# Chunked attention inside a macaron block: scores from stacked high and low parts in one single-pass matmul for two heads

## The chip, the cores and the metric

The kernel runs on one core of a Trainium2 chip. The metric is the device time in microseconds (us) of one launch; three runs of the kernel before gave 2193.93, 2199.20 and 2204.51, a median of 2199.2. In the profile PE is TensorE (PEld its weight loads), DVE is VectorE, ACT is ScalarE, POOL is GpSimd, and SP is the engine that issues most of the DMAs.

## The reference

```python
x = x + 0.5 * ffn(layernorm(x))          # 16 experts, top-k routing, and a shared one
x = x + attention(layernorm(x))
x = x + 0.5 * ffn(layernorm(x))

# attention: x is 4096 x 256, 16 heads of 16, chunks of 128 tokens (32 chunks)
q, k, v = proj(wq, bq), proj(wk, bk), proj(wv, bv)
s_intra = einsum('bhctd,bhcsd->bhcts', q, k) * scale
intra = einsum('bhcts,bhcsd->bhctd', softmax(s_intra), v)
k_means, v_means = k.mean(axis=3), v.mean(axis=3)
s_inter = where(causal, einsum('bhctd,bhjd->bhctj', q, k_means) * scale, -inf)
inter = einsum('bhctj,bhjd->bhctd', softmax(s_inter), v_means)
return (intra + inter).reshape(B, S, E) @ wo.T + bo
```

Everything is float32. Each head has only 16 channels, so a contraction over one head fills 16 of the 128 rows of TensorE's array.

## The kernel before

The program has three stages in a row: the first feed-forward layer, the attention, the second feed-forward layer. Only the attention is edited in its work. It runs over 8 blocks `b` of 512 tokens, and each block over 4 chunks `j` of 128 tokens; `n = 4 * b + j` counts the 32 chunks, and `s` is the parity of the block. Every engine has its own instruction list, written out by hand, and the engines meet by semaphores. A chunk's list on each engine has the work of the chunk (its probabilities, its heads, its output, and the scores of the next chunk `n + 1`) and up to four or five places `piece(k)`, where work for the next block is slipped in. Which piece stands in which chunk `j` sets the order of the work.

The work of one chunk on TensorE is: `turn` (transposes of the probabilities, four times four), `inter_turn`, `heads_turn` of the chunk before, `inter_products`, `products` (four times), `inter_scores`, `output` of the chunk before, and `scores` of the next chunk (four pieces `i`, four heads each). VectorE takes each piece of scores through a row maximum and a subtraction (`scores(n, i)`), ScalarE through the exponential. There are two PSUM banks for scores, so TensorE's piece `i` waits until VectorE has subtracted piece `i - 2`. Four more banks (`turn0` to `turn3`) hold all other results in turn; `take` makes TensorE wait until the bank's last reader is done.

For the next block the pieces do: `x_turn`, `x_high`, `x_low` (transposed input, split into a high and a low part, so that a product of float32 accuracy is made of three single-pass matmuls, `split3`), `project` (q and k, two column groups `g` each), `values`, `key_means` and `value_means`, and on VectorE `statistics`, `scale` and `norm` for the block after that.

The scores of four heads are one plain float32 matmul of 128 rows by 512 columns: the stationary side is `Q` (128 channels of one column group), and the moving side is `KE`, in which GpSimd has put each head's keys beside zeros for the rows of the other heads:

```python
pe.matmul(S[i % 2][:], Q[s][:, g, j * P:(j + 1) * P],
          KE[:, g, j, h:h + 4, :].rearrange("p h k -> p (h k)"), start=True, stop=True
          ).then_inc(sem["s_mm"], 1)
```

`KE` is made by `keys(b, j)` on GpSimd, in chunks `j = 2` and `j = 3` of the block before. The sums of x over a chunk, from which the means of k and v come, are made on GpSimd by halving (`x_sums`).

## Time and profile before

| | us |
|---|---|
| median of 3 runs | 2199.2 |
| the profiled execution, its own time | 2196.18 |
| its span, first to last instruction | 2194.0 |
| attention, about | 831 to 1362 |
| one full block of four chunks in it, undisturbed | 61.7 to 62.2 |
| last block (no pieces) | 49.2 |
| busy over the whole span: PE / DVE / ACT / POOL | 92% / 68% / 38% / 28% |

The shares of the whole span mix three stages. The attention takes about a quarter of it, and the change has to be read from the rows of that quarter alone. Times in a timeline are start and length of merged records. The next start on the same engine, rather than the length, tells what an operation costs in a row of others, since the length of a matmul contains the time until its result is out.

### The profile page before, as it was taken

The page shows a single profiled execution, that of the slowest core. Times are in us where ns is not written, and L with a number is a line of the kernel's source. Part 1 is how long each engine was busy: PE and PEld are TensorE (multiplying, and loading weights), DVE is VectorE, ACT ScalarE, POOL GpSimd, SP SyncE. Part 2 cuts the span into 40 slices and gives each one's busy share as a digit, 9 for nine tenths or more (in the row PEclk, how much of TensorE's full clock was granted, in tenths as well). Part 3 has the DMA queues.
Part 4 walks back from the last instruction along what each step waited for, and adds up shares of the span by engine and source line. Part 5 has one row for each costly group of instructions (what it writes and reads, how often), then busy time and mean ns, then how long its engine had stood idle before and what let it go on. Part 6 is the DMA issues. An engine that isn't in the chain of part 4 may idle for free. (4 is left out here: it accounts for less than half of the span.)

```text
span 2194.0 us, 36855 instructions
## 1 busy us (share of the span) xinstructions
PE 2026.9 (92%) x12628; PEld 1736.7 (79%) x12628; DVE 1489.6 (68%) x3016; ACT 836.6 (38%) x1434; POOL 620.1 (28%) x477
## 2 busy tenths in 40 slices
PE   5998899999999985999999997699799999999996
PEld 4887788888888873777777786587688888888886
DVE  6774677777777744677777775777377777676763
ACT  6333333333333322445545443623233333333331
POOL 0001032323242325544444440000122323232322
PEclk9999899999999996999999998799999999999998
DMA  8312354544454421000000000822244444444441
GB/s 257 73 23 45 112 125 109 123 108 123 109 122 109 121 35 57 1 20 20 20 21 20 1 11 20 261 51 30 51 124 119 113 119 113 118 113 118 113 118 20
DMA packets 107212, 184.61 MB, mean 84 GB/s; under 512 B 18976, under 2 KB 68704, under 8 KB 106848
## 3 DMA queue, kind: packets, MB, share of 16 engines
q1 hardware_dynamic: 74080, 140.19, 21.5%
q0 software_dynamic: 33024, 43.01, 11.5%
q8 instruction: 64, 1.05, 0.2%
q14 instruction: 44, 0.36, 0.0%
HBM read 144.89 MB, written 46.66 MB: 87 GB/s over the span
## 5 line engine op out<-in xcount | busy, mean ns | idle before, releaser
L115 PEld LDWEIGHTS f_e_o<-f_w_part,f_e_h_part 128*128 128x128 f32 x3072 | 406.0, 190 | 30.1 <-DVE f_e_h_part L384 9.2
L115 PE MATMUL f_e_o<-f_w_part,f_e_h_part 128*128 128x256 f32 x3072 | 414.5, 285 | 7.9 <-DVE f_e_h_part L384 7.9
L115 PE MATMUL f_e_g<-f_xth,f_w_part 128*128 128x512 f32 x1024 | 372.5, 405 | 21.3 <-PEq L141 21.3
L361 ACT ACTIVATE f_e_gelu<-f_e_g 128x512 f32<-128x512 f32 x256 | 154.0, 602 | 615.0 <-PE f_e_g L115 615.0
L115 PE MATMUL f_e_u<-f_xth,f_w_part 128*128 128x512 f32 x1024 | 361.0, 393 | 0.0
L368 DVE TENSOR_TENSOR f_e_h<-f_e_gelu,f_e_u 128x512 f32<-128x512 f32 x256 | 175.2, 684 | 258.8 <-ACT f_e_gelu L361 169.5
L994 DVE TENSOR_TENSOR f_w_part<-f_w_raw,f_w_part 128x768 fp32r<-128x768 f32 x248 | 236.3, 953 | 71.3 <-ACT f_w_part L953 71.3
L115 PEld LDWEIGHTS f_e_g<-f_xth,f_w_part 128*128 128x128 f32 x1024 | 194.5, 190 | 58.4 <-issue 21.6
L115 PEld LDWEIGHTS f_e_u<-f_xth,f_w_part 128*128 128x128 f32 x1024 | 193.1, 189 | 44.0
L953 ACT ACTIVATE f_w_part<-f_w_raw 128x768 fp32r<-128x768 f32 x248 | 209.4, 844 | 27.3 <-DMA f_w_raw<-in_expert_w 27.0
L115 PE MATMUL f_e_g<-f_xtl,f_w_part 128*128 128x512 f32 x512 | 203.5, 398 | 0.0
L115 PE MATMUL f_e_u<-f_xtl,f_w_part 128*128 128x512 f32 x512 | 200.4, 391 | 0.0
L914 POOL DMA_INDIRECT f_gathered<-table,f_index x120 | 124.0, 1033 | 265.9 <-DVE f_index L326 237.4
L924 POOL DMA_INDIRECT out<-f_e_out,f_index x60 | 106.2, 1770 | 276.3 <-ACT f_e_out L966 262.6
L924 POOL DMA_INDIRECT x_after_ffn<-f_e_out,f_index x60 | 105.7, 1762 | 276.9 <-ACT f_e_out L966 245.1
L384 DVE TENSOR_TENSOR f_e_h_part<-f_e_h,f_e_h_part 128x512 fp32r<-128x512 f32 x256 | 177.3, 693 | 8.8
L1634 PE MATMUL at_scores<-at_k_by_head,at_q 128*128 128x512 f32 x256 | 140.5, 631 | 0.8 <-DVE at_probs L1454 0.8
L1302 ACT ACTIVATE at_probs_t<-at_turn 128x512 f32<-128x512 f32 x128 | 76.1, 595 | 148.3 <-PE at_turn L1649 147.5
L1673 PEld LDWEIGHTS at_heads_ps<-at_v,at_probs_t 128*128 128x128 f32 x1024 | 128.4, 196 | 4.8 <-issue 4.8
L1673 PE MATMUL at_heads_ps<-at_v,at_probs_t 128*128 128x17 f32 x1024 | 128.3, 258 | 0.0
L1232 POOL TENSOR_TENSOR at_k_by_head<-at_k,const_own_head 128x1024 f32<-128x1024 f32 x64 | 121.7, 1934 | 0.8 <-ACT at_k L1319 0.8
L1450 DVE TENSOR_REDUCE at_max<-at_scores 128x4 f32<-128x512 f32 x128 | 87.9, 687 | 49.4 <-PE at_scores L1634 49.0
(207 smaller groups left out, 3317.2 us busy)
## 6 DMA issues: line engine op xcount, KB each, us to landing
f_w_raw<-in_expert_w SPq DMA_DIRECT2D x248, 384.0 KB, 3.1
table<-f_p_xn SPq DMA_DIRECT2D x16, 512.0 KB, 4.8
f_p_x<-in_x SPq DMA_DIRECT2D x8, 512.0 KB, 5.4
x_after_ffn<-f_s_y POOLq DMA_DIRECT2D x8, 512.0 KB, 6.1
at_x<-x_after_ffn SPq DMA_DIRECT2D x8, 512.0 KB, 4.6
x_after_attention<-at_y SPq DMA_DIRECT2D x8, 512.0 KB, 3.1
f_p_x<-x_after_attention SPq DMA_DIRECT2D x8, 512.0 KB, 4.6
out<-f_s_y POOLq DMA_DIRECT2D x8, 512.0 KB, 6.0
```

Source lines behind the costliest of these rows:

```text
L115: ins = pe.matmul(out, lhs[a], rhs[b], start=first and n == 0, stop=last and n == 2, skip_group_check=True)
L361: self.nc.scalar.activation(self.GEL[u % 2][:], self.GP[u % 2][:], ACT.Gelu).then_inc(self.gelu_done, 1)
L368: dve.tensor_tensor(self.HF[u % 2][:], self.GEL[u % 2][:], self.UP[u % 2][:], ALU.mult).then_inc(self.hf_ready, 1)
L384: engine.tensor_tensor(self.HP[u % 2][1][:], self.HF[u % 2][:], self.HP[u % 2][0][:].bitcast(F32), ALU.subtract).then_inc(self.ready, 1)
L914: pool.indirect_dma_start(XG[q][:, t, :], None, table, bass.IndirectOffsetOnAxis(IDX[q][:, t:t + 1], 0)).then_inc(gathered[q], 16)
L924: pool.indirect_dma_start(acc, bass.IndirectOffsetOnAxis(IDX[q][:, t:t + 1], 0), EO[q][:, t, :], None, compute_op=ALU.add).then_inc(scatte ...
L953: nc.scalar.activation(W[0][:, place(u), :], WR[:, u % RAW, :], ACT.Copy).then_inc(w_hi, 1)
L994: dve.tensor_tensor(W[1][:, place(u), :], WR[:, u % RAW, :], W[0][:, place(u), :].bitcast(F32), ALU.subtract).then_inc(w_lo, 1)
L1232: pool.tensor_tensor(KE[:, g, j], KF[:, g, j * P:(j + 1) * P].unsqueeze(1).broadcast_to([P, GH, P]), con["own_head"].unsqueeze(2).broadcas ...
L1450: dve.tensor_reduce(MX[:, i, :], s4, AX_X, ALU.max).then_inc(sem["max_ready"], 1)
L1634: pe.matmul(S[i % 2][:], Q[s][:, g, j * P:(j + 1) * P], KE[:, g, j, h:h + 4, :].rearrange("p h k -> p (h k)"), start=True, stop=True).then ...
L1673: ins = pe.matmul(OB[:, h * (HD + 1):(h + 1) * (HD + 1)], PT[i % 2][:, q * P:(q + 1) * P], V[s][:, j, h, :], start=True, stop=True)
```

## The change

1. The scores become single-pass matmuls. q and k are each split into a high and a low part. For a pair of heads, 96 contraction rows hold three terms of 32 rows (two heads of 16): q is stacked as high, low, high, and k as high, high, low. The keys of the two heads of a pair stand in different columns (`a`) with zeros in the other head's rows, so that one matmul of 128 by 256 gives the scores of two heads. Each piece `i` has now two such matmuls in place of one float32 matmul of 512 columns.
2. The stacks are built by DMA. The parts are stored to DRAM (`q_rows`, `k_rows`, 8 DMAs of 256 KB for a block) and loaded back onto other partitions: 3 DMAs of 512 KB for q (32 partitions each) and 24 DMAs of 64 KB for k (16 partitions each; 6 for each chunk `j`). All are issued by SP, in the order of its list.
3. GpSimd's `keys` and `x_sums` are gone. VectorE gets a reduction for the sums of x (`x_low`), and the low parts of q and k (`queries_low`, `keys_low`). ScalarE gets one more activation for each group of q.
4. The pieces are moved: q and k are projected in `j = 0`, means and values in `j = 1`, the norm in `j = 2`, and the transpose and split of x for the block after the next stand in `j = 3`.
5. Before the first chunk, the low parts of the weights are made on VectorE instead of GpSimd, GpSimd zeroes the key stack, and the input of the second block is loaded earlier.
6. Two semaphores of the feed-forward layers are now shared by both layers and never cleared, as three others were already.

```diff
-            def scores(n, j, s, i):
+            def scores(n, b, j, s, i):
 
                 at_least(pe, sem["sub_ready"], 4 * n + i - 1)
-                g, h = i // 2, 4 * (i % 2)
-
-                pe.wait_ge(sem["ke_ready"], DC * n + g + 1)
-                pe.matmul(S[i % 2][:], Q[s][:, g, j * P:(j + 1) * P],
-                          KE[:, g, j, h:h + 4, :].rearrange("p h k -> p (h k)"), start=True, stop=True
-                          ).then_inc(sem["s_mm"], 1)
+                if i == 0:
+                    if j == 0:
+                        pe.wait_ge(sem["q_loaded"], 16 * TERMS * (b + 1))
+                    pe.wait_ge(k_loaded[j], 16 * 2 * TERMS * (b + 1))
+                for k in range(2):
+                    p = 2 * i + k
+                    ins = pe.matmul(S[i % 2][:, k * 2 * P:(k + 1) * 2 * P], QE[s][0:STACK, p, j * P:(j + 1) * P],
+                                    KB[0:STACK, j, p].rearrange("r a k -> r (a k)"), start=True, stop=True)
+                ins.then_inc(sem["s_mm"], 1)
...
+            def store(b):
+                at_least(sp, sem["q_loaded"], 16 * TERMS * b)
+                sp.wait_ge(sem["q_lo"], DC * (b + 1))
+                for k in range(2):
+                    for g in range(DC):
+                        sp.dma_start(q_rows[k, g * P:(g + 1) * P, :], QP[k][:, g, :].bitcast(F32)).then_inc(sem["q_stored"], 16)
+                for j in range(TPB):
+                    at_least(sp, k_loaded[j], 16 * 2 * TERMS * b)
+                sp.wait_ge(sem["k_lo"], DC * (b + 1))
+                for k in range(2):
+                    for g in range(DC):
+                        sp.dma_start(k_rows[k, g * P:(g + 1) * P, :], KP[k][:, g, :].bitcast(F32)).then_inc(sem["k_stored"], 16)
 
+            def load(b):
+                sp.wait_ge(sem["q_stored"], 16 * 2 * DC * (b + 1))
+                at_least(sp, sem["s_mm"], 4 * TPB * (b - 1))
+                for t in range(TERMS):
+                    sp.dma_start(QE[b % 2][2 * HD * t:2 * HD * (t + 1)].bitcast(F32),
+                                 q_parts[Q_KIND[t]].rearrange("p r x -> r p x")).then_inc(sem["q_loaded"], 16)
+                sp.wait_ge(sem["k_stored"], 16 * 2 * DC * (b + 1))
+                if b == 0:
+                    sp.wait_ge(sem["k_zeroed"], 1)
+                for j in range(TPB):
+                    at_least(sp, sem["s_mm"], 4 * (TPB * (b - 1) + j + 1))
+                    for t in range(TERMS):
+                        for a in range(2):
+                            r = HD * a
+                            sp.dma_start(KB[2 * HD * t + r:2 * HD * t + r + HD, j, :, a, :].bitcast(F32),
+                                         k_parts[K_KIND[t]][:, r:r + HD, j * P:(j + 1) * P].rearrange("p r x -> r p x")
+                                         ).then_inc(k_loaded[j], 16)
...
             def x_low(b, c):
                 t = TB[turn_bank(PIECES[X_PIECES[c]])]
                 dve.wait_ge(sem["x_hi"], DC * b + c + 1)
+                dve.tensor_reduce(XM[:, c, :], t[:].rearrange("p (t k) -> p t k", k=P), AX_X,
+                                  ALU.add).then_inc(sem["x_sums"], 1)
                 dve.tensor_tensor(XT[1][:, c, :], t[:], XT[0][:, c, :].bitcast(F32),
                                   ALU.subtract).then_inc(sem["x_lo"], 1)
...
+            def queries_low(b, s, g):
+                dve.wait_ge(sem["q_hi"], DC * b + g + 1)
+                dve.tensor_tensor(QP[1][:, g, :], Q[s][:, g, :], QP[0][:, g, :].bitcast(F32),
+                                  ALU.subtract).then_inc(sem["q_lo"], 1)
+
+            def keys_low(b, g):
+                dve.wait_ge(sem["k_hi"], DC * b + g + 1)
+                dve.scalar_tensor_tensor(KP[1][:, g, :], TB[turn_bank(PIECES[2 + g])][:], BC[:, 1, g:g + 1],
+                                         KP[0][:, g, :].bitcast(F32), ALU.add, ALU.subtract).then_inc(sem["k_lo"], 1)
...
                 def piece(k):
                     if final:
                         return
-                    if j == 0 and k in X_PIECES:
-                        x_low(b + 1, X_PIECES.index(k))
-                    if j == 1 and k == 1:
+                    if j == 0 and k == 1:
                         x_means(b + 1)
-                    if j == 1 and k == 2:
+                    if j == 0 and k in (2, 3):
+                        queries_low(b + 1, 1 - s, k - 2)
+                    if j == 0 and k == 4:
+                        for g in range(DC):
+                            keys_low(b + 1, g)
+                    if j == 1 and k == 0:
                         key_means(b + 1)
-                    if j == 1 and k == 3:
+                    if j == 1 and k == 1:
                         value_means(b + 1)
-                    if j == 2 and k >= 2:
-                        values(b + 1, 1 - s, k - 2)
+                    if j == 1 and k in (3, 4):
+                        values(b + 1, 1 - s, k - 3)
+                    if j == 3 and k in (2, 3) and not last:
+                        x_low(b + 2, k - 2)
```

`piece(4)` is new: it stands on VectorE behind the last piece of scores of a chunk, while `piece(2)` and `piece(3)` stand ahead of it.

On TensorE, at the border of two chunks, before the change: the end of the chunk `j = 1` and the start of `j = 2` in a block. `at_turn` is the four turning banks, `[waits ...]` the semaphores that a row waits for.

```order
L1681 MATMUL at_turn<-const_ident,at_heads 128x128 [waits at_vb_ready,at_heads_ready]
L1681 MATMUL at_turn<-const_ident,at_heads 128x128
L115 MATMUL at_turn<-at_xt_part,at_w_part 128x512 [waits at_kt_ready,at_x_lo]
L115 MATMUL at_turn<-at_xt_part,at_w_part 128x512 x5
L1649 MATMUL at_turn<-const_ident,at_probs 128x128 [waits at_pt_ready,at_exp_ready]
```

Now, at the border of `j = 0` and `j = 1`, after the last of the four projections:

```order
L115 MATMUL at_turn<-at_xt_part,at_w_part 128x512 [waits at_q_hi,at_x_lo]
L115 MATMUL at_turn<-at_xt_part,at_w_part 128x512 x5
L1688 MATMUL at_scores<-at_k_stack,at_q_stack 128x256 [waits at_sub_ready]
L1688 MATMUL at_scores<-at_k_stack,at_q_stack 128x256
L1703 MATMUL at_turn<-const_ident,at_probs 128x128 [waits at_pt_ready,at_exp_ready]
L1703 MATMUL at_turn<-const_ident,at_probs 128x128 x3
L1710 MATMUL at_turn<-const_ident,at_inter_probs 128x128 [waits at_pt_ready,at_iexp_ready]
L1710 MATMUL at_turn<-const_ident,at_inter_probs 128x128 x3
L1735 MATMUL at_turn<-const_ident,at_heads 128x128 [waits at_k_lo,at_heads_ready]
L1735 MATMUL at_turn<-const_ident,at_heads 128x128
```

The transpose of the heads waited for the bank of the value means, which VectorE reads well ahead of the chunk's end. It now waits for the bank of the last key projection, which VectorE reads (`k_lo`) behind the chunk's last scores.

On VectorE, after the change: the end of `j = 3` and the start of `j = 0` of the next block, with the split of x.

```order
L1433 TENSOR_REDUCE at_x_sum<-at_turn 128x4 [waits at_x_hi]
L1435 TENSOR_TENSOR at_xt_part<-at_turn,at_xt_part 128x512
L1433 TENSOR_REDUCE at_x_sum<-at_turn 128x4 [waits at_x_hi]
L1435 TENSOR_TENSOR at_xt_part<-at_turn,at_xt_part 128x512
L1484 TENSOR_REDUCE at_max<-at_scores 128x4 [waits at_s_mm]
L1488 TENSOR_TENSOR at_probs<-at_scores,at_max 128x512 [waits at_pt_mm,at_max_ready]
L1523 TENSOR_TENSOR at_heads_t<-at_turn,at_heads_t 128x256 [waits at_ot_hi]
```

And on TensorE at the same place:

```order
L1735 MATMUL at_turn<-const_ident,at_heads 128x128 [waits at_x_lo,at_heads_ready]
L1735 MATMUL at_turn<-const_ident,at_heads 128x128
L115 MATMUL at_turn<-at_xt_part,at_w_part 128x512 [waits at_x_lo]
L115 MATMUL at_turn<-at_xt_part,at_w_part 128x512 x5
L1703 MATMUL at_turn<-const_ident,at_probs 128x128 [waits at_pt_ready,at_exp_ready]
L1703 MATMUL at_turn<-const_ident,at_probs 128x128 x3
```

The split of x stood in `j = 0`, and the first projection in `j = 1`, a whole chunk later. Now the two stand on either side of one border: the first projection is near the head of `j = 0`, and its last input is among the last things that VectorE does in `j = 3`.

## Rows read from the trace of the kernel before

**Rows 1.** Costliest groups of the page: busy, mean ns.

```profile
L384 DVE TENSOR_TENSOR f_e_h_part<-f_e_h,f_e_h_part 128x512 fp32r<-128x512 f32 x256 | 177.3, 693 | 8.8
```

**Rows 2.** Windows: an undisturbed block, and the last block; columns named in the first line.

```profile
core 0: us, PE busy (x) PEld busy (x) DVE busy (x) ACT busy (x) POOL busy (x), PEclk, DMA share, GB/s
1047.27:1109.42 62.15, 59.53 (x391) 48.69 (x390) 46.66 (x98) 30.65 (x53) 29.50 (x25) 1.00 0.06 18
1312.97:1362.16 49.19, 46.30 (x314) 37.82 (x312) 32.64 (x64) 22.51 (x42) 7.54 (x6) 0.97 0.03 12
```

**Rows 3.** Timeline of PE: start and length of `inter_turn`, once in a chunk.

```profile
1047.27 0.60 PE L1656 MATMUL at_turn<-const_ident,at_inter_probs 128*128 128x128 f32 x4
1059.58 0.60 PE L1656 MATMUL at_turn<-const_ident,at_inter_probs 128*128 128x128 f32 x4
...
1075.09 0.60 PE L1656 MATMUL at_turn<-const_ident,at_inter_probs 128*128 128x128 f32 x4
...
1109.42 0.60 PE L1656 MATMUL at_turn<-const_ident,at_inter_probs 128*128 128x128 f32 x4
```

**Rows 4.** Timeline of PE: single operations and the start of the next.

```profile
1058.20 1.10 PE L1634 MATMUL at_scores<-at_k_by_head,at_q 128*128 128x512 f32 x2
1059.14 0.60 PE L1649 MATMUL at_turn<-const_ident,at_probs 128*128 128x128 f32 x4
...
1067.28 1.13 PE L1641 MATMUL at_inter_ps<-at_k_means_by_head,at_q 128*128 128x256 f32 x4 [1.64 <-DVE at_inter_heads L1474]
...
1082.58 1.75 PE L115 MATMUL at_turn<-at_xt_part,at_w_part 128*128 128x512 f32 x6
1084.16 0.88 PE L115 MATMUL at_turn<-at_w_part,at_heads_t 128*128 128x256 f32 x6
1084.88 1.02 PE L1634 MATMUL at_scores<-at_k_by_head,at_q 128*128 128x512 f32 x2
...
1106.62 1.67 PE L115 MATMUL at_turn<-at_w_part,at_xt_part 128*128 128x256 f32 x12
1108.12 1.02 PE L1634 MATMUL at_scores<-at_k_by_head,at_q 128*128 128x512 f32 x2
```

**Rows 5.** Groups with shapes apart, 896 to 1316 us: busy, mean ns.

```profile
L1485 DVE TENSOR_TENSOR at_heads<-at_heads,at_inter_heads 128x256 f32<-128x256 f32 x27 | 19.6, 726 | 0.9
...
L1232 POOL TENSOR_TENSOR at_k_by_head<-at_k,const_own_head 128x1024 f32<-128x1024 f32 x56 | 106.7, 1938 | 0.0
```

**Rows 6.** Timeline of DVE: scores, norm, a dense chunk, statistics.

```profile
837.86 0.16 DVE L193 TENSOR_TENSOR at_rstd<-at_rstd,at_vareps 128x4 f32<-128x4 f32 x1
...
1060.75 0.68 DVE L1450 TENSOR_REDUCE at_max<-at_scores 128x4 f32<-128x512 f32 x1
...
1062.07 0.17 DVE L191 RECIPROCAL at_rstd<-at_std 128x4 f32<-128x4 f32 x1
...
1062.64 1.82 DVE L193 TENSOR_TENSOR at_rstd<-at_rstd,at_vareps 128x4 f32<-128x4 f32 x1
...
1066.19 0.42 DVE L1489 TENSOR_TENSOR at_heads_t<-at_turn,at_heads_t 128x256 fp32r<-128x256 f32 x1
...
1077.18 0.41 DVE L1489 TENSOR_TENSOR at_heads_t<-at_turn,at_heads_t 128x256 fp32r<-128x256 f32 x1
...
1110.55 1.40 DVE L173 BATCH_NORM_STATS2 at_stats<-at_x 128x6 f32<-128x256 f32 x4
...
1112.60 0.42 DVE L1489 TENSOR_TENSOR at_heads_t<-at_turn,at_heads_t 128x256 fp32r<-128x256 f32 x1
```

**Rows 7.** DMA issues: size of each, median us from issue to landing; one issue's length.

```profile
x_after_attention<-at_y SPq DMA_DIRECT2D x8, 512.0 KB, 3.1
...
f_w_raw<-in_shared_w SPq DMA_DIRECT2D x2, 1536.0 KB, 8.8
f_w_raw<-in_expert_w SPq DMA_DIRECT2D x2, 1536.0 KB, 12.7
...
1362.19 0.36 SPq L1202 DMA_DIRECT2D x_after_attention<-at_y  x1
```

**Rows 8.** Timeline of PE: the first scores of the attention.

```profile
859.38 1.88 PE L1634 MATMUL at_scores<-at_k_by_head,at_q 128*128 128x512 f32 x4
```

More of the change, by code:

```diff
@@ L1088, in __init__ @@
         self.SLOT = m.sb("slot", [P, E, NT], BF16)
-        self.seeded, self.added = m.sem("seeded"), [m.sem(f"added{s}") for s in range(2)]
+        self.seeded, self.added = m.sem("seeded"), dma_sems[3:5]
         self.COL = m.sb("column", [P, E, NT], BF16)
@@ L1109, in wait_gathered, with wait_added @@
         engine.wait_ge(self.gathered[q], 16 * TPB * (count + self.layer * E // 2))
+    def wait_added(self, engine, s, count):
+        if not (isinstance(count, int) and count <= 0):
+            engine.wait_ge(self.added[s], 16 * (count + self.layer * NB // 2))
     def wait_scattered(self, engine, experts):
@@ L1135, in turn_bank, with attention @@
     return use % 4
[L1138 removed]
+def attention(nc, name, con, x_in, out, w_in, bias_in, row_bias_in, q_rows, k_rows):
     with ExitStack() as ctx:
@@ new lines, in _ @@
+            store(0)
+            load(0)
+            for b in range(NB + 1):
+                if b:
+                    sp.wait_ge(sem["y_ready"], TPB * b)
+                    sp.dma_start(out_v[:, (b - 1) * TPB:b * TPB, :], Y[(b - 1) % 2][:]).then_inc(stored[(b - 1) % 2], 16)
+                if b + 2 < NB:
+                    sp.wait_ge(nm.xn_ready, TPB * (b + 1))
+                    sp.wait_ge(sem["xb_ready"], b + 1)
+                    sp.dma_start(X[b % 2][:], x_v[:, (b + 2) * TPB:(b + 3) * TPB, :]).then_inc(x_loaded[b % 2], 16)
+                if b + 1 < NB:
+                    store(b + 1)
+                    load(b + 1)
@@ L1348, in piece @@
                         return
[L1349 to L1354 removed]
+                    if j == 0:
+                        if k < 2:
+                            queries(b + 1, 1 - s, k)
+                        else:
+                            keys_high(b + 1, k - 2)
+                    if j == 3 and k in X_PIECES and not last:
+                        x_high(b + 2, X_PIECES.index(k))
                 evacuate(n, 0)
@@ L1364, in chunk @@
                 evacuate(n, 1)
-                if j == 3 and not last:
+                if j == 2 and not last:
                     nm.root(act, b + 2, s)
@@ L1391, in _ @@
             for g in range(DC):
-                keys(0, g)
+                keys_high(0, g)
+            for c in range(DC):
+                x_high(1, c)
             for i in range(3):
@@ L1537, in chunk @@
                     scores(n + 1, 3)
+                piece(4)
+                if j == 1 and not last:
+                    statistics(i + 1, b + 2, s)
                 if j == 2 and not last:
-                    statistics(i + 1, b + 2, s)
-                if j == 3 and not last:
                     nm.scale(dve, b + 2, s)
-                if j == 3 and not last:
+                if j == 2 and not last:
                     for t in range(TPB):
@@ L1556, in _ @@
                 norm(0, 0, t)
+            for k in range(4):
+                dve.wait_ge(sem["w_hi"], k + 1)
+                dve.tensor_tensor(W[1][:, k], WR[:, k], W[0][:, k].bitcast(F32), ALU.subtract).then_inc(sem["w_lo"], 1)
             for c in range(DC):
@@ L1691, in output, with chunk @@
                 ins.then_inc(sem["y_mm"], 1)
-            def chunk(n, j, s, b, final, start):
+            def chunk(n, j, s, b, final, start, last):
                 nxt = not (final and j == TPB - 1)
                 nj, ns = (j + 1) % TPB, (1 - s if j == TPB - 1 else s)
+                nb = b + 1 if j == TPB - 1 else b
                 def piece(k):
@@ L1759, in body @@
                     for j in range(TPB):
-                        chunk(b * TPB + j, j, s, b, last and s == 1, first(i) and s == 0 and j == 0)
+                        chunk(b * TPB + j, j, s, b, last and s == 1, first(i) and s == 0 and j == 0, last)
             for c in range(DC):
@@ L1772, in _ @@
             value_means(0)
+            for c in range(DC):
+                x_turn(1, c)
             for i in range(4):
-                scores(0, 0, 0, i)
+                scores(0, 0, 0, 0, i)
             pe.wait_ge(sem["km_ready"], DC)
```

145 lines of the change are left out of this document (60 added, 85 removed).

## The prediction

> **What bounds the kernel now.** I read the windows first, for one undisturbed block of attention: TensorE is busy 59.5 of 62.15 us, VectorE 46.7, ScalarE 30.7, GpSimd 29.5 [rows 2]. So TensorE sets the pace, and VectorE, with three quarters of it, is the next bound. The starts of `inter_turn` split that block into its chunks: 12.3 us for `j = 3`, 15.5 for `j = 0`, and 34.3 for `j = 1` and `j = 2` together [rows 3]. `j = 3` has no pieces on TensorE, so 12.3 is the price of a bare chunk; the last block is four of those, 49.2 us [rows 2]. Then the timelines of the two engines give the price of each operation as start to next start. The reader should see in them that VectorE's load already reaches TensorE at one place: in `j = 0` it waits 1.64 us for VectorE, which is late from the norm [rows 4, 6].
>
> **The removed work.** A piece of scores costs TensorE 1059.14 - 1058.20 = 0.94 us. Six single-pass matmuls of 256 columns take 1084.88 - 1084.16 = 0.72 us, and twelve of another kind 1.50, so 0.12 to 0.13 each [rows 4]. Two of them, with something for the change of operands, are 0.30. The gain is 0.64 us for each of 128 pieces: 2.56 us a chunk, a bare chunk of 9.7 us, 82 us over the attention if all of it reached the end. GpSimd loses its key products, 56 x 1.94 us in seven blocks [rows 5]. These are off the path, but VectorE was held up beside them: the tiny step of the norm that takes 0.16 us alone takes 1.82, and the sum of the heads averages 0.73 us [rows 5, 6]. I count the norm's 1.7 us a block as gone. The Trainium skill (SBUF — State Buffer, Who interferes with whom) says that a VectorE instruction with two SBUF inputs and a GpSimd one that reads SBUF lock each other out for a whole instruction; by that rule the same 1.7 us, and the excess of the heads, go away.
>
> **The added work.** On VectorE, a maximum and subtraction of one piece of scores take 1062.07 - 1060.75 = 1.32 us in a row, so 0.61 to 0.7 for one 128x512 operation; one of the feed-forward's splits has 0.69 [rows 1, 6]. A block adds six of these (two sums of x, two q lows, two k lows): 3.9 us against the 1.7 us won. A bare chunk of VectorE's is 9.0 us: 1077.18 - 1066.19 = 11.0, less two x splits of 0.6 and small waits of 0.8 [rows 6]. Norm with its scale is 4.12 us up to 1066.19, 2.5 without the hold-up; statistics 2.05 [rows 6]; values 4 x 0.33 and means about 0.7 are sized like the other 256-wide operations, about half of a 512-wide one. Dense, VectorE needs in the new order 11.7 us in `j = 0`, 13.1 in `j = 1`, 11.5 in `j = 2`, 11.4 in `j = 3`: 47.7. TensorE needs 9.7 plus four projections of 1.5 [rows 4] = 15.6; 9.7 plus means 1.6 and values 3.0 = 14.2; 9.7; and 9.7 plus the transposes of x 0.8 = 10.5: 50.0. ScalarE's extra two activations are covered, as it is busy half the time [rows 2].
>
> **What the borders of chunks cost.** The loads are equal now, but in different chunks, so neither engine covers the other. I walk one block with time 0 at TensorE's last scores of `j = 1`. VectorE then still has those scores (1.3), the second half of the values (0.7) and the statistics (2.0): it starts `j = 2` 4.3 us late. TensorE ends `j = 2` at 10.9. VectorE has the heads at 12.7, the last scores at 14.0, scale and norm at 16.5. So TensorE waits in `j = 3` for the heads (to 12.7), then for the inter heads (to 17.5), and ends at 22.9. VectorE has the next heads at 24.2 and the split of x, now with its sums, 2.4 us later, at 26.6. The first projection stands near the head of `j = 0` and needs that split: TensorE waits from 24.6 to 26.7, 2.1 us. It ends `j = 0` at 40.8. Behind its last scores VectorE does 1.3 us of scores and 1.2 us of k lows, to 44.2; TensorE needs the bank of the last key projection for `heads_turn`, is there at 41.7, and waits 2.5 us. With values and means it ends `j = 1` at 57.3. A row of DVE operations that never waits long has slips of 0.1 us at its semaphores, so I take 58.0 against 62.15: 4.2 us a block for six blocks, 25 us. The bounds of this term: 52.7 (each chunk at its busier engine, 15.6 + 14.2 + 11.5 + 11.4, no wait at a border) gives 57 us; 60, with two more us of such waits, gives 13.
>
> The seventh block has no norm and no split: 17.9 + 16.5 + 10.4 + 9.9 = 55 against 62.15, so 7 us. The last block is bare: 4 x 10.0 = 40 against 49.2, 9 us. The first block has its x split done ahead of the loop, 2.5 us.
>
> **The stacks.** k's low parts are ready at 44.2. From there: issue of four stores at 0.4 us and landing 3.1, then, already issued behind the stores, 1.5 MB of q in 8.8 to 12.7 us, then the first chunk's six key loads, 0.38 MB, 2 to 3 us at that pace [rows 7]: about 16 to 20 us, at 60 to 64. The first scores that need them stand in `j = 3`, 15.2 us behind the end of `j = 1` by the walk above: 57.3 + 15.2 = 72.5. Cover: 28 us, so nothing is waited for in the loop; if it went, each us beyond 28 would cost 7 us in all. For q on 32 and k on 16 partitions no row has the pace, hence the wide bounds below. The Trainium skill (SBUF — State Buffer, Door 1: The DMA port swizzle) says that 32 partitions reach half of the ports (189 GB/s at 1 MiB) and 16 a quarter (104 GB/s). By it the q loads take 8.3 us and the six key loads 3.8: an estimate, and the loop would still be covered, the start 1 us longer.
>
> Ahead of the loop there is no cover. The first scores start at 859.38 [rows 8]; the values and means (3.0 and 2 us) stand between the key projection and them, so k's low parts are there at about 855, and the chain above ends at 868 to 872. I take +10 us (bounds +5 to +20, the latter at half the pace).
>
> **The sum.** 25 + 7 + 9 + 2.5 - 10 = 34 us. The profiled execution took 2196.2 by its own time (span 2194.0, 2.2 around it), so 2162; the median of the runs is 3.0 above that execution, so 2165.
>
> **Rivals.** *The borders cost less* (each engine catches up elsewhere): half of the waits gone gives 55.3 a block, 16 us more gain, 2149; none left, 2133. For it speaks that in the block before TensorE loses only 2.6 us in all [rows 2]; against it, that two waits come from VectorE's order, and a faster TensorE makes them longer. *The stacks come late in the loop*, the rival on the other side: if the narrow loads run far below the pace of the 1.5 MB rows, say at a third of it, q takes 26 to 38 us, and with stores and the first keys the path is 38 to 50 us, not 18. `scores` at `i = 0` then waits 10 to 22 us in each of seven blocks, 70 to 150 us: 2235 to 2320. It decides from a path of 28 us, and the kernel gets slower from 33. For it: 35 DMAs a block go through one queue in order, small and narrow ones among them. Against it: DMA engines were busy 6% in that block [rows 2], and a threefold slowing has no row. A milder form, a path of 30 to 32 us and a longer start, gives 2180 to 2200. *The clock falls*: TensorE now idles 8 us a block. Before, a wait of 1.64 us left the granted clock of that block at 1.00, the full 2.4 GHz [rows 2, 4]; the last block shows 0.97. If it fell to the low level for some 3 us a block, that is 1.5 us each, 2176.
>
> **How the numbers follow.** The forecast with its own range of 2153 to 2180, the clock case in it: 0.54. Borders cheaper, 2130 to 2153: 0.22. Stacks late by a little, 2180 to 2200: 0.12. Stacks late by much, above: 0.12. The range 2133 to 2193 leaves out the last case and the far edges of two others. This kernel can be told from no change at about 0.5%, 11 us, so faster (below 2188): 0.54 + 0.22 + a quarter of the third = 0.79; same: 0.09; slower 0.12.
>
> **What the profile after would show.** Scores on TensorE as pairs with a next start 0.25 to 0.35 us on; a block of four chunks in 57 to 59 us, with `j = 0` the longest, about 18; TensorE's idle time before `heads_turn` in `j = 1` released by VectorE's k low, some 2.5 us, before the first projection by the x split, some 2 us, and before `inter_scores` in `j = 3`; VectorE at 48 of 58 us; the norm's step at 0.16 us; the first scores near 869; no idle time released by a stack's DMA in the loop. Idle time before scores behind a DMA would make the prediction wrong, as would chunks that do not add up by the busier engine.

## The result, and the profile after

The changed kernel takes 2244.7 us (median of 4 runs, 2238.6 to 2249.5) against 2198.3 (4 runs of before beside it): a ratio of 1.0213, 95% interval 1.0193 to 1.0233. It is slower by 46 us. The forecast was 2165, so 80 us are to be found. The profiled execution took 2249.5 by its own time, with a span of 2247.7.

The page's slices come first: the granted clock in tenths, in 40 slices of the span, of the kernel before and then of the changed one.

```profile
PEclk9999899999999996999999998799999999999998
```

```profile
PEclk9999999999999977777888889599989999999998
```

The attention stands in the 16th to the 25th slice before, and in the 15th to the 25th now. The eight from the 17th to the 24th read 9 before and now 7 or 8. Outside the attention only the slices beside it have changed by more than one.

The same windows as in [rows 2], for the third block's end and the fourth block's first chunks: `j = 3`, `j = 0`, `j = 1`, `j = 2`, and last the bare block.

```profile
core 0: us, PE busy (x) PEld busy (x) DVE busy (x) ACT busy (x) POOL busy (x), PEclk, DMA share, GB/s
1079.34:1092.60 13.26, 12.15 (x89) 11.37 (x90) 11.56 (x29) 7.34 (x14) 1.05 (x1) 0.87 0.11 31
1092.60:1116.34 23.74, 21.56 (x106) 19.09 (x105) 13.77 (x26) 10.16 (x18) 3.44 (x2) 0.71 0.15 45
1116.34:1139.58 23.24, 20.18 (x119) 19.31 (x118) 12.94 (x27) 6.41 (x12) 2.94 (x4) 0.71 0.85 194
1139.58:1151.03 11.45, 9.91 (x83) 9.28 (x81) 10.16 (x26) 8.21 (x13) 1.05 (x1) 1.00 0.13 34
1355.89:1398.56 42.67, 39.45 (x321) 37.14 (x321) 35.98 (x70) 24.22 (x44) 4.19 (x4) 1.00 0.07 23
```

`j = 2` takes 11.45 us (10.9 in the walk) and `j = 3` 13.26 (12.0). `j = 0` takes 23.74 where the walk had 17.9, and `j = 1` 23.24 where it had 16.5; in these two the granted clock is 0.71, the lowest of the block. TensorE counts as busy there for 20 to 21.6 us, with work worth 15.6 and 14.2. Is that long waits or long matmuls? The timeline of TensorE tells: the second border first, `j = 0` to `j = 1`.

```profile
1115.90 0.60 PE L1703 MATMUL at_turn<-const_ident,at_probs 128*128 128x128 f32 x4
1116.34 0.60 PE L1710 MATMUL at_turn<-const_ident,at_inter_probs 128*128 128x128 f32 x4
1120.00 0.66 PE L1735 MATMUL at_turn<-const_ident,at_heads 128*128 128x128 f32 x2 [3.06 <-DVE at_k_part L1454]
1120.45 1.75 PE L1668 MATMUL at_turn<-at_x_means,at_w_raw 128*128 128x32 f32 x8
1122.02 1.09 PE L1703 MATMUL at_turn<-const_ident,at_probs 128*128 128x128 f32 x4
...
1126.18 0.77 PE L1688 MATMUL at_scores<-at_k_stack,at_q_stack 96*128 96x256 f32 x2
...
1132.37 1.15 PE L115 MATMUL at_turn<-at_w_part,at_heads_t 128*128 128x256 f32 x6
1133.35 0.41 PE L1688 MATMUL at_scores<-at_k_stack,at_q_stack 96*128 96x256 f32 x2
```

The wait for k's low part is there, 3.06 us where 2.5 was forecast. But behind it every operation lasts twice as long: four transposes 1.09 instead of 0.60, a pair of scores 0.77 instead of 0.40, until about 1132.4. TensorE runs at 1.2 GHz for 12 us, and half of that is lost. The first border looks the same, with the split of x:

```profile
1092.60 0.60 PE L1710 MATMUL at_turn<-const_ident,at_inter_probs 128*128 128x128 f32 x4
1094.54 0.44 PE L1735 MATMUL at_turn<-const_ident,at_heads 128*128 128x128 f32 x2 [1.35 <-DVE at_xt_part L1435]
1095.82 2.92 PE L115 MATMUL at_turn<-at_xt_part,at_w_part 128*128 128x512 f32 x6 [0.84 <-DVE at_xt_part L1435]
1098.54 1.05 PE L1703 MATMUL at_turn<-const_ident,at_probs 128*128 128x128 f32 x4
...
1109.45 0.87 PE L115 MATMUL at_turn<-at_w_part,at_heads_t 128*128 128x256 f32 x6
```

Two waits of 2.2 us together (2.1 forecast), and some 13 us at the low clock, until about 1109. A third, short one stands in `j = 3`:

```profile
1080.57 0.44 PE L1735 MATMUL at_turn<-const_ident,at_heads 128*128 128x128 f32 x2 [0.57 <-DVE at_heads L1519]
...
1085.24 2.04 PE L1695 MATMUL at_inter_ps<-at_k_means_by_head,at_q 128*128 128x256 f32 x4 [0.54 <-DVE at_inter_heads L1508]
1087.08 1.06 PE L1643 MATMUL at_turn<-const_ident,at_xn 128*128 128x128 f32 x4
1087.79 1.15 PE L115 MATMUL at_turn<-at_w_part,at_heads_t 128*128 128x256 f32 x6
```

By these lengths the low stretches come to 3 + 13 + 12 = 28 us a block. The windows say the same: at two levels, one half of the other, a window was low for 2 x (1 - granted clock) of its length, 3.4 + 13.8 + 13.5 = 30.7 us. Half of it is lost, 14 to 15 us; the block from 1020.88 to 1092.60, with 71.7 us, is 13.7 above the walk's 58.0. Over all seven blocks with pieces, 883.75 to 1366.55, the granted clock is 0.81: 183 of 483 us low, and 92 lost.

The low stretches do not keep to the waits, though. In the sixth block `j = 0` has its waits of 2.3 us as always and takes 17.8 us at a granted clock of 1.00, the walk's 17.9. Its `j = 3` then takes 17.0 at 0.60, though the longest wait in it is 0.24 us and the last longer one, 1.30 us, ended almost ten us before:

```profile
1286.27 1.11 PE L1710 MATMUL at_turn<-const_ident,at_inter_probs 128*128 128x128 f32 x4 [0.24 <-ACT at_inter_probs L1349]
...
1292.10 0.78 PE L1688 MATMUL at_scores<-at_k_stack,at_q_stack 96*128 96x256 f32 x2
```

The other steps in rows. A pair of scores is 0.32 us in the median from its start to the next, 0.34 in the rows here: forecast 0.30. Nothing in the loop waits for a stack, though the loads take 8.4 and 6.5 us and the DMA engines stand at 0.85 of their time in `j = 1`.

```profile
1078.16 0.51 PE L1688 MATMUL at_scores<-at_k_stack,at_q_stack 96*128 96x256 f32 x2
1078.50 0.60 PE L1703 MATMUL at_turn<-const_ident,at_probs 128*128 128x128 f32 x4
```

```profile
at_q_stack<-q_rows SPq DMA_DIRECT2D x24, 512.0 KB, 8.4
at_k_stack<-k_rows SPq DMA_DIRECT2D x192, 64.0 KB, 6.5
```

On VectorE, the sum of the heads answers to [rows 5], and the operations that the change adds follow, all near the 0.69 us of [rows 1]:

```profile
L1519 DVE TENSOR_TENSOR at_heads<-at_heads,at_inter_heads 128x256 f32<-128x256 f32 x24 | 10.2, 425 | 0.8
L1454 DVE SCALAR_TENSOR_TENSOR at_k_part<-at_turn,at_bias_col,at_k_part 128x512 fp32r<-128x512 f32 x12 | 8.4, 743 | 0.0
...
L1435 DVE TENSOR_TENSOR at_xt_part<-at_turn,at_xt_part 128x512 fp32r<-128x512 f32 x12 | 8.2, 681 | 0.0
```

The sum of the heads fell from 726 to 425 ns, with GpSimd's key products gone. The first scores, on TensorE, against [rows 8]:

```profile
874.36 0.98 PE L1688 MATMUL at_scores<-at_k_stack,at_q_stack 96*128 96x256 f32 x3 [10.22 <-DMA at_k_stack<-k_rows]
```

They are 15.0 us later than before. 10.2 of them are the wait for the stack, as forecast. The rest comes from a new collision ahead of it, which the timelines of VectorE and then of GpSimd show:

```profile
836.93 3.07 DVE L180 TENSOR_SCALAR at_vareps<-at_meanvar 128x4 f32<-128x4 f32 x1
...
840.49 2.20 DVE L192 TENSOR_TENSOR at_rstd<-at_rstd 128x4 f32<-128x4 f32 x1
```

```profile
833.05 6.93 POOL L1261 MEMSET at_k_stack<- 128x8192 f32 x1
...
840.33 2.34 POOL L1271 TENSOR_TENSOR at_x_plus_bias<-at_x,at_bias_row 128x1024 f32<-128x1024 f32 x1
```

Two steps of the norm, 0.17 us each in the loop, take 3.07 and 2.20 and end with the GpSimd instruction beside them: 840.00 with 839.98, and 842.69 with 842.67. The Trainium skill (SBUF — State Buffer, Who interferes with whom) describes both cases: a `tensor_scalar` may need the port pair that VectorE shares with GpSimd, a VectorE instruction with two SBUF inputs contends with a GpSimd instruction that reads SBUF, and the engine that comes second waits for a whole instruction. The trace agrees in both places, by these ends.

### The profile page after: what moved, and what is told of

It is laid out like the page before. It is cut to its first block and busy times, and to the rows that moved or that the text cites. A ratio compares the mean times of both kernels' runs of the same rounds, so it can differ in the third digit from the quotient of the medians.

```text
span 2247.7 us, 36936 instructions
## 1 busy us (share of the span) xinstructions
PE 2028.8 (90%) x12628; PEld 1794.1 (80%) x12628; DVE 1508.8 (67%) x3068; ACT 846.2 (38%) x1450; POOL 454.4 (20%) x346
## 5 line engine op out<-in xcount | busy, mean ns | idle before, releaser
L1727 PEld LDWEIGHTS at_heads_ps<-at_v,at_probs_t 128*128 128x128 f32 x1024 | 149.3, 223 | 0.6
L1727 PE MATMUL at_heads_ps<-at_v,at_probs_t 128*128 128x17 f32 x1024 | 147.3, 279 | 0.0
L1290 POOL TENSOR_TENSOR at_inter<-at_inter,at_inter_max 128x512 f32<-128x512 f32 x32 | 33.6, 1049 | 460.5 <-DVE at_inter_max L1499 460.5
L375 DVE CAST f_e_h_part<-f_e_h 128x512 fp32r<-128x512 f32 x256 | 112.8, 440 | 8.8
L115 PEld LDWEIGHTS f_s_o<-f_w_part,f_s_h_part 128*128 128x128 f32 x768 | 99.7, 190 | 20.1 <-DVE f_s_h_part L384 9.1
```

Of the source, the lines that this page charges most:

```text
L115: ins = pe.matmul(out, lhs[a], rhs[b], start=first and n == 0, stop=last and n == 2, skip_group_check=True)
L375: ins = engine.tensor_copy(self.HP[u % 2][0][:], self.HF[u % 2][:])
L1290: pool.tensor_tensor(SI[:], SI[:], IM[:].unsqueeze(2).broadcast_to([P, H, NC]), ALU.subtract).then_inc(sem["isub_ready"], 1)
L1727: ins = pe.matmul(OB[:, h * (HD + 1):(h + 1) * (HD + 1)], PT[i % 2][:, q * P:(q + 1) * P], V[s][:, j, h, :], start=True, stop=True)
```

## The experiments

Chunks are counted from the starts of `inter_turn`. "Block" below is the mean length of the second to the sixth block of a run: 63.3 us before, 70.8 after. In the fourth, `j = 3` is as a rule 1 to 5 us longer, where the loop turns over.

**fill.** TensorE is given something to do in the two waits, so that they stay and the idleness goes.

```diff
+            def fill(count, n):
+                if count:
+                    pe.wait_ge(sem["heads_ready"], n)
+                for _ in range(count):
+                    pe.matmul(OB[:, 272:512], W[0][:, 0, 0, 0:P], W[0][:, 0, 1, 0:240], start=True, stop=True, ...)
...
                 inter_turn(n)
+                if not final and not start:
+                    fill({0: 12, 1: 22}.get(j, 0), n)
                 if not start:
                     heads_turn(n - 1)
+                if not final and not start:
+                    fill({0: 7}.get(j, 0), n)
                 piece(0)
```

> The changed kernel with dummy matmuls (128x240, into an unused part of the heads' bank) put where TensorE waits in j = 0 and j = 1: 12 ahead of heads_turn and 7 ahead of the first projection in j = 0, 22 ahead of heads_turn in j = 1. They add work and remove no wait. Theory (the waits at the two borders bring the clock down, and the low clock behind each is what costs): matmuls behind the two places keep the short durations of full clock, a block falls from 71.7 us to 58 to 60, total 2244.7 - 6 x 12 = about 2170. Rival (the thinner stream of single-pass scores lets the clock fall, waits or not): the fill is a small part of the block, clock and block stay, 2240 to 2250.

Measured: 2187.1 us (3 runs), ratio 0.9967 (0.9929 to 1.0004). Block 59.5; the third one has chunks of 17.7, 17.2, 11.5 and 11.8 (the walk: 17.9, 16.5, 10.9, 12.0). The waits are filled, and what follows runs at full length:

```profile
1059.22 1.62 PE L1751 MATMUL at_heads_ps<-at_w_part 128*128 128x240 f32 x12 [0.28 <-DVE at_heads L1519]
...
1060.82 1.03 PE L1751 MATMUL at_heads_ps<-at_w_part 128*128 128x240 f32 x7
1061.70 1.66 PE L115 MATMUL at_turn<-at_xt_part,at_w_part 128*128 128x512 f32 x6
...
1076.50 2.71 PE L1751 MATMUL at_heads_ps<-at_w_part 128*128 128x240 f32 x22
1079.80 0.41 PE L1735 MATMUL at_turn<-const_ident,at_heads 128*128 128x128 f32 x2 [0.58 <-DVE at_k_part L1454]
1080.04 0.98 PE L1668 MATMUL at_turn<-at_x_means,at_w_raw 128*128 128x32 f32 x8
```

41 useless matmuls a block win some 55 us against the changed kernel (each beside its runs of before: 9 us faster here, 46 slower there), and the chunks of the second and third block are those of the walk. The time is still 17 us above the 2170 expected. The seven blocks take 417 us against 483, but low stretches are left elsewhere: two bare chunks near the end, one of them in the last block, take 16.3 us at a granted clock of 0.58 instead of 10.7, the longest wait in them being 0.31 us.

**fill_j1.** The 22 in `j = 1` alone.

> Run fill with the dummy matmuls in j = 1 alone (22 ahead of heads_turn). Theory (each wait brings its own low stretch): j = 1 falls from 23.2 to about 17, j = 0 keeps 23.7, block 65, total 2210 to 2220. Rival (one wait in a block is forgiven, it takes both to bring the clock down): j = 0 falls too, block near 60, below 2195.

Measured: 2216.6 us (one run), block 65.1. `j = 1` takes 16.9 to 17.2 from the second block on, as the theory has it, and `j = 0`, left alone, stays long in some blocks, so that the rival is out. But it does not keep its 23.7 either: it takes 17.3 to 25.1. In the third block its two waits are 2.2 us as in the changed kernel, and it takes 17.7 at a granted clock of 1.00, and `j = 3` of that block takes 17.2 at 0.60, with no wait over 0.5. So a low stretch goes where its wait is filled, but not every such wait has one.

**banks.** The cause on VectorE is taken away instead: the second transpose of x and the two key projections stand in other banks, the first low part of k and the second of q stand a piece earlier and the key means a piece later, so that the heads' transpose has less to wait for.

```diff
-USE_PROBS, USE_INTER, USE_HEADS, USE_OUT, PIECES = (0, 4, 5, 8), 1, 2, 7, (3, 6, 11, 10)
+USE_PROBS, USE_INTER, USE_HEADS, USE_OUT, PIECES = (0, 4, 5, 8), 1, 2, 7, (3, 6, 10, 11)
...
-                    if j == 0 and k == 4:
-                        for g in range(DC):
-                            keys_low(b + 1, g)
+                    if j == 0 and k in (3, 4):
+                        keys_low(b + 1, k - 3)
```

> The changed kernel with the turning banks of the two key projections swapped, so that heads_turn in j = 1 waits for the first key low part, which VectorE now makes ahead of the last scores; the same helps j = 2 after the values; key means move one piece later. Theory (waits bring the clock down): the wait of 3.1 us in j = 1 goes, j = 1 falls from 23.2 to about 15, the wait in j = 0 stays with its low clock, block about 63, total about 2190. Rival (thin stream): only the 3.1 and 1.3 us of waits themselves go, at most 4 us a block, 2215 to 2225.

Measured: 2186.3 us (4 runs), 0.996 (0.9936 to 0.9984), block 61.3. `j = 1` is 16.1 to 16.4 from the second block on instead of 22.0 to 23.7, with no dummy matmul. `j = 0` still goes both ways: 23.7 to 25.2 in the second, fourth and sixth block, 16.3 to 19.2 in the third, fifth and seventh.

**plain.** The scores of the changed kernel as plain float32 matmuls on the same 96 rows, which fills TensorE's time between the waits.

```diff
-QE[s][0:STACK, p, j * P:(j + 1) * P],
+QE[s][0:STACK, p, j * P:(j + 1) * P].bitcast(F32),
```

(and the same for the keys)

> The changed kernel with its order, stacks, DMAs and waits, but the scores as plain float32 matmuls on the same 96 rows (2 x 256 columns a piece, dense and about 0.9 us instead of 0.3). Theory (waits alone bring the clock down): the waits at the borders of j = 0 and j = 1 stay (1.5 to 3 us), the clock still falls behind them, block 72 or more, 2245 or above. Rival (the thin stream decides together with the waits): with dense scores the same waits leave the clock up, and the block is that of the kernel before plus the waits, 63 to 66 us, 2205 to 2225: faster than the changed kernel although its scores cost three times as much.

Measured: 2239.7 us (one run), between the two. In the first four blocks the clock stays up behind the waits and a block takes 63.2 to 66.4; from the fifth on `j = 1` takes 23.7 to 25.4. The same wait, in two blocks of this one run:

```profile
973.71 0.41 PE L1735 MATMUL at_turn<-const_ident,at_heads 128*128 128x128 f32 x2 [2.04 <-DVE at_k_part L1454]
...
974.77 0.63 PE L1703 MATMUL at_turn<-const_ident,at_probs 128*128 128x128 f32 x4
...
1310.62 0.41 PE L1735 MATMUL at_turn<-const_ident,at_heads 128*128 128x128 f32 x2 [2.04 <-DVE at_k_part L1454]
...
1312.40 1.09 PE L1703 MATMUL at_turn<-const_ident,at_probs 128*128 128x128 f32 x4
```

2.04 us both times, behind the same operations. Once the clock held, once it fell. So neither the length of a wait nor the work around it settles it alone.

**before_late.** The kernel before, with its float32 scores, gets a wait of the same kind: half of the values moves behind the last scores, where the next heads wait for its bank.

```diff
-                    if j == 2 and k >= 2:
-                        values(b + 1, 1 - s, k - 2)
+                    if j == 2 and k in (2, 4):
+                        values(b + 1, 1 - s, k // 2 - 1)
...
                 if j == 2 and not last:
                     statistics(i + 1, b + 2, s)
+                piece(4)
```

> The kernel before, with one edit on VectorE: in j = 2 the second half of the values is written behind the last scores and the statistics instead of ahead of the last scores, so that heads_turn in j = 3 waits for its bank, about 3 us in each block. Scores stay plain float32. Theory (a wait of 3 us brings the clock down whatever the scores are): a low stretch behind each wait, block 62 to 70 us, total 2198 + 6 x 8 = about 2245. Rival (only with the thin stream): the block grows by the wait alone, 3 us, 2215.

Measured: 2244.7 us (one run), block 71.0, `j = 3` 18.7 to 23.6 instead of 12.3 to 14.1. A wait and the doubled lengths behind it:

```profile
1061.43 0.44 PE L1682 MATMUL at_turn<-const_ident,at_heads 128*128 128x128 f32 x2 [3.32 <-DVE at_v L1428]
...
1063.34 1.83 PE L1674 MATMUL at_heads_ps<-at_v,at_probs_t 128*128 128x17 f32 x8
1065.01 2.05 PE L1635 MATMUL at_scores<-at_k_by_head,at_q 128*128 128x512 f32 x2
```

The new scores aren't needed for such a loss. One misplaced reader of a bank does as much harm to the old kernel as the change did. Of the 49 us about 20 are the waits themselves, which in `j = 3` grow from 6 to 26 us over the seven blocks; the rest is the low clock.

**tiny_dma.** The stacks' transfers carry 16 columns each instead of 128 or 512, so nearly no bytes (most of q and k is left out of the result that way). For this GpSimd also zeroes the stacks of q ahead of the loop, 7 us more.

> The changed kernel with the same number of stack DMAs, but each of 16 columns only (64 bytes a row), so the scores are not those of the reference. It leaves out nearly all bytes, and keeps order, counts and waits. Theory (stacks are hidden in the loop): blocks stay at 70 to 72 us with the same low clock, only the start gets shorter by 5 to 8 us, total about 2238. Rival (the stacks' traffic slows the loop or the matmuls beside it): blocks shorten by several us each, total below 2220.

Measured: 2240.7 us (one run), block 68.6, `j = 0` and `j = 1` up to 23.8 and 23.7, at granted clocks down to 0.70. The low stretches stand without the transfers' bytes. At most a small share of the loss could be theirs: the seven blocks take 475 us against 483, and two blocks of one run differ by more than these 8. The start was to be 5 to 8 us shorter and is 1: the wait for the stack falls from 10.2 to 2.1 us, but the added zeroing holds VectorE's norm up instead.

**both.** As banks, and the statistics, the norm, the transposes of x and the split of x one chunk earlier, with the next input's load ahead of the output's store, so that the first projection does not meet the split at a border.

```diff
-                if j == 1 and not last:
+                if j == 0 and not last:
                     statistics(i + 1, b + 2, s)
-                if j == 2 and not last:
+                if j == 1 and not last:
                     nm.scale(dve, b + 2, s)
...
-                    if j == 3 and k in (2, 3) and not last:
+                    if j == 2 and k in (2, 3) and not last:
                         x_low(b + 2, k - 2)
```

> The changed kernel with both borders' waits taken away by order: the swapped banks of run banks, and all of the input side one chunk earlier (load ahead of the output's store, statistics in j = 0, scale and norm in j = 1, transpose and split of x in j = 2), so that the first projection finds its input long done. Theory (the waits bring the clock down, the walk of the two engines is right otherwise): chunks at their busier engine, 15.6 + 15 + 11.5 + 10.7 = about 53 us a block against 71.7, clock near full; total 2187 of the filled kernel - 6 x 5 = 2150 to 2160. Rival (the thin stream lets the clock fall by itself once TensorE waits at all): low stretches remain in most blocks, 60 us a block, 2190.

Measured: 2176.3 us (4 runs), 0.991 (0.9889 to 0.9931). Block 59.3: the theory's 53 is missed, and the rival's 60 is met, with a low stretch left in six of the seven blocks. The time is between the theory's 2160 and the rival's 2190. The third block by chunk:

```profile
1003.62:1019.50 15.88, 15.22 (x106) 13.76 (x105) 11.77 (x24) 10.39 (x18) 3.44 (x2) 1.00 0.10 35
1019.50:1036.90 17.40, 14.85 (x118) 13.81 (x117) 14.37 (x36) 9.09 (x15) 2.93 (x4) 1.00 0.89 233
1036.90:1049.50 12.60, 12.21 (x90) 11.42 (x89) 10.94 (x27) 6.55 (x13) 1.05 (x1) 0.86 0.38 67
1049.50:1061.67 12.17, 10.27 (x84) 9.40 (x82) 10.83 (x20) 5.82 (x11) 1.05 (x1) 1.00 0.28 77
```

TensorE is busy 52.6 of 58.05 us; the 5.5 between are waits, about half of them in `j = 1` and none over 1.4 at a time, and a short low stretch is left in `j = 2` (0.86). The border of `j = 0` is cured, with 15.8 to 16.6 us in every block; the 53 is missed because the two engines still wait for each other, and for the low stretches.

**both_start.** As both, with the zeroing in sixteen parts, the residual behind the means, and the stack of q for the first chunk loaded first.

> Run both, with the start mended: the zeroing of the key stack in 16 pieces instead of one of 6.9 us, the first x_plus_bias after the first means, and for the first block only the queries of chunk 0 loaded ahead of the first keys, the rest behind them. The start cost 15 us: 10.2 us of waiting for the stacks, about 5 us of VectorE held up beside GpSimd. Theory (both are real and add up): VectorE's norm ahead of the loop is 4 us earlier and the first scores another 3 to 5 us, total 7 to 9 us below run both. Rival (VectorE is not held by the zeroing, or the loads are bound by latency, not bytes): under 3 us.

Measured: 2172.5 us (4 runs, 2161.6 to 2182.2), 0.9908 (0.9882 to 0.9934). The norm's two steps are back at 0.53 and 0.16 us, the wait for the stack at 4.2, and the loop starts at 875.2 instead of 886.4; the stack's wait was 9.6 in both. So both causes are real. Of these 11 us only 4 show in the medians, between the theory's 7 to 9 and the rival's 3, and within the spread.

**start_fill** and **fill_inter.** Dummy matmuls in what is left, ahead of the heads' transpose; in the second also ahead of `inter_scores`.

```diff
+                    fill({3: 14, 2: 6, 1: 8}.get(j, 0), n)
                     heads_turn(n - 1)
```

```diff
+                    fill({3: 12, 1: 8}.get(j, 0), n)
                     heads_turn(n - 1)
...
+                        fill({1: 7, 2: 3, 3: 3}.get(j, 0), n)
                     inter_scores(n + 1, nj, ns)
```

> The kernel of both_start, with dummy matmuls (result never read) that TensorE issues in the second, third and fourth chunk of each group of four heads, ahead of the transposes that may wait: 14, 6 and 8 of them. Theory (short waits of tenths of a microsecond in the loop still bring the clock down for some 3 us at a time, and this is what stands between the 57 to 60 us of its blocks and the 53 of the walk): the short low stretches go, a block takes 53 to 55 us, and the time is about 2150. Rival (the dummy matmuls cost as much as the short low stretches do): blocks of 57 to 60 as before, and a time of about 2170.

> The kernel of both_start with dummy matmuls at each place where its waits stand: 12 in the fourth and 8 in the second chunk of a group of four ahead of the transpose of the heads, and 3, 3 and 7 (third, fourth, second chunk) ahead of the scores against the chunk means, where start_fill had none and still waited 0.77 us. Theory (a low stretch needs idle time at TensorE, and covering the last places of it removes the rest): the second chunk takes 17.4 us in every block instead of up to 20, a block 56 to 57 us, and the time is 2155 to 2165. Rival (the dummies cost what the dips cost, and nothing is left to win without taking the waits away): 2168 to 2175 again.

Measured: 2170.7 us (0.9878, 0.9832 to 0.9923) and 2170.3 (0.9884, 0.9856 to 0.9912), blocks 59.6 and 58.4. The theory of both expectations fails in its gain. fill_inter did hold `j = 1` at 17.1 to 17.5, and its granted clock is 0.965 over the span where both_start has 0.958; but the time is the same. Dummies pay where long low stretches stand (fill), not for short ones: there they cost as much as they save.

**both_plain.** both, with the plain float32 scores.

> The kernel of the run both, with the scores as plain float32 matmuls on the 96 rows (each passes four times as long as the float32r ones). Theory (the waits alone bring the clock down): waits of over a microsecond are still there behind x split and the low part of k, the short low stretches stay, and a block takes 64 us or more. Rival (short waits bring it down only where the stream around them is thin): with the long scores the short low stretches go, the granted clock stands at 1.00 in most of the loop, and a block takes 62 to 64 us by the sum of its matmuls.

Measured: 2197.1 us (one run), block 61.7.

```profile
1026.15:1043.75 17.60, 17.31 (x127) 15.72 (x126) 13.72 (x34) 8.85 (x14) 2.93 (x4) 1.00 1.01 252
```

The clock is up and the short low stretches are gone, as the rival said. But the run does not decide between the two, because the theory's premise failed too: with the longer scores TensorE hardly waits in `j = 0` and `j = 1`, 0.27 us at the longest. It does price the new scores in this order: both is 21 us under it, with its short low stretches counted in. In the two profiled executions the seven blocks give 20 (409 against 429) and the bare chunks 4 x 1.6 = 6. That is what is left of the 82 us which the scores alone were worth at the start of the prediction.

## Why the prediction was wrong

**The failed step is the clock.** The prediction had the waits, and asked what they do to the clock; it answered from one row, a wait of 1.64 us behind which the clock stood at 1.00 [rows 4], and allowed for "some 3 us a block" at the low level, 2176. Measured are 28 to 31 us in the block shown, and 183 us in all seven. The sum of the misses closes it: the seven blocks take 483 us where the walk gives 55.5 + 5 x 58.0 + 55 = 400.5, so 82; the start 5 more; the bare block 2.7 more. That is 90, and the measured span of 2247.7 is 88 above the 2160 forecast for it. The low clock took 92 by the granted clock, so without it the seven blocks would have stood at some 391, a little below the walk. fill shows the cause: with the idleness covered and the waits kept, the block falls to 59.5, and in two blocks to the walk's 58.

The row was right as a row; one occurrence was taken for a rule. The same trace of the kernel before has the same wait with the other outcome, in the second block:

```profile
941.07 1.13 PE L1641 MATMUL at_inter_ps<-at_k_means_by_head,at_q 128*128 128x256 f32 x4 [1.64 <-DVE at_inter_heads L1474]
...
943.80 1.91 PE L1634 MATMUL at_scores<-at_k_by_head,at_q 128*128 128x512 f32 x2
```

The scores behind it take 1.91 us instead of 1.02 to 1.10 [rows 4]. And `j = 0` of the fifth block, 1123.47 to 1141.65, stands at a granted clock of 0.72, behind a wait of 1.50 where the loop turns over. So the trace of before already held the other outcome, in blocks that the prediction did not read. plain shows the same with a wait of 2.04 within one run. The Trainium skill (TensorE: Matmul & The Clock Gate, A second HAM failure mode: psum-queue depth-cycling) describes a like case: TensorE idles briefly but often between groups of matmuls that go through PSUM banks in turn, and the clock swings between its two levels. The trace agrees with it: 0.71 in the two chunks with waits of 2.2 and 3.1 us. The trace of before gives the price: some 10 us low in that fifth block, 5 of them lost. An order that adds waits at two borders a block should have been priced with long low stretches at both, a rival that the prediction had only in a mild form.

**The walk was right in its places.** These waits stood where they were put and were released by what was named: `heads_turn` behind k's low part 3.06 us (2.5), the split of x 2.2 (2.1), heads and inter heads in `j = 3` 0.57 and 0.54, where the walk has 1.5 for the two (12.0 less 10.5 of work). In the fifth block `j = 0` has no wait and takes 16.4 us at a granted clock of 0.91, which is 15.0 without the low part, against 15.6. The first block's `j = 0` has 15.5, but that is no test: it holds a wait of 2.4 us, and has no heads and no output of a chunk before to work on.

**The price of the scores was right**, 0.32 against 0.30 a pair. The bare chunk is 10.67 us, not 10.0, still 1.6 less than the 12.3 before.

**The stacks** were hidden in the loop: no scores there wait for a transfer. Ahead of the loop they cost the 10 us forecast. The start cost 15, within its bounds; the other 5 are the norm's steps beside GpSimd's new zeroing and the instruction that now follows it. The prediction used the same rule to give VectorE its 1.7 us back in the loop, rightly, and did not ask where the change puts new GpSimd work beside VectorE's.

**What stays open**: what decides whether a wait of 0.5 to 2.3 us brings the clock down. The runs show waits of 1.64 (before), 2.04 (plain) and 2.2 us (the border of `j = 0` in banks) with both outcomes and don't name the difference. Nor do they settle whether the thin stream of short scores has a part in it. In the four bare chunks behind the last piece no wait is over 0.6 us, and still one or two of them stand at 0.58 to 0.66 in fill, fill_j1, banks, start_fill and tiny_dma; in plain and both_plain none does, but there the bare chunks have no such waits either.

**A better version**: both_start, 2172.5 us, 1% under the kernel before. With two borders put right, the change wins some 23 of the 34 us that were forecast; waits and short low stretches are left.

## What to carry to other kernels

A wait of TensorE has two prices: its own length, and half of the time that TensorE then spends at 1.2 GHz. Here the second was mostly 6 to 7 us for a wait of 2 to 3. When work on TensorE becomes shorter while VectorE's stays, walk the borders, and price each new wait with and without the low clock; look for low stretches in every block of the trace before, not in one; a few dummy matmuls in the waits tell in one run which it is. If they win, move the reader that releases the bank, don't keep the dummies.

## What the runs showed of the hardware

Two things were not expected. The time at 1.2 GHz is out of proportion to what sets it off: 12 to 13 us behind waits of 2.2 and 3.1 us, through which TensorE was at work with no wait over 0.2 us, and some 3 us behind two waits of 0.5. In before_late waits of 2.4 to 4.5 us do the same to a kernel whose scores take three times as long, 0.94 us a piece against 0.32: `j = 3` stands at 0.70 to 0.83 in every block. And the same wait of 2.04 us, behind the same work, left the clock alone at 973.71 and brought it down at 1310.62 of one run. A kernel that has such waits does not have one time for a block but a spread: 54.9 to 67.8 us in banks, against 61.1 to 61.4 for four of five blocks of both_plain, which has none over 0.9 in them.
